# Layer 0 of a graph network: comparands of the one-hots in PSUM, statistics and support products first, biases and diagonal off TensorE

## What was changed

- In every `tensor_tensor` that compares with the counting row 0, 1, 2, ... (the ranking's one-hots, the scatter's lane and block one-hots, the loop's edge one-hots), that row is read from a PSUM bank instead of SBUF: bank 0 for group 0, bank 7 later. The running sum takes its second operand from there too, and the ranking's shift its base. Bank 7 so falls out of the mixer's pair: `attend`, `mlp_out` and `last_out` use one bank and wait for the tile before, not for the one before that. The pick and the scatter's value product still read SBUF twice.
- Ahead of the loop: x is loaded first and the edges behind it; statistics come before the ranking; the 32x32 blocks of the support weight are built by VectorE, not GpSimd; ScalarE copies the flipped tiles out, not VectorE; the scatter of group 0 begins with the 21st support tile, with 6 lane and 4 payload buffers in place of 2 and 2.
- Mixer: the two bias products of one row (`ones` x `b2`, `ones` x `ln2b`) and the product with a diagonal are gone. b2 is added to ln1_b (b1 is corrected for it by four small products, once), ln2's scale and bias are applied by ScalarE while it copies the flipped tile, in two instructions for one, and TensorE flips back by a transpose.

```diff
 # plan()
-        put("last_add", t, s + 8)
+        put("last_add", t, s + 7)
...
 # phase_graph0
+        early_bank, late_bank = m.psum[0], m.psum[7]
+        count_of = lambda bank: bank[:, 0:WIDE]
+        base_of = lambda bank: bank[:, 160:160 + T]
+        first_lane = [low[:, s * PB * P:(s + 1) * PB * P].rearrange("p (u l) -> p u l", u=PB) for s in range(6)]
+        first_pay = [flat[:, s * FPAY:(s + 1) * FPAY] for s in range(4)]
...
 # scalar: support tiles
-            for t in range(T):
-                act.wait_ge(s_supp, t + 1)
-                past(act, s_store[t % 2], 16 * (t // 2))
-                act.activation(flat2(td[t % 2]), second[t % 2][:, 0:C], ACT.Copy).then_inc(s_sup, 1)
+            for t in range(T + 1):
+                if t < T:
+                    act.wait_ge(s_flip, t + 1)
+                    act.activation(xnT[:, :, t * P:(t + 1) * P], halves(first[t % 2][:, 0:C]), ACT.Copy).then_inc(s_xt, 1)
                 if t + 2 < T:
                     support_norm(t + 2)
+                if t > 0:
+                    act.wait_ge(s_supp, t)
+                    past(act, s_store[(t - 1) % 2], 16 * ((t - 1) // 2))
+                    act.activation(flat2(td[(t - 1) % 2]), second[(t - 1) % 2][:, 0:C], ACT.Copy).then_inc(s_sup, 1)
...
 # scalar: last_turn
-                        act.activation(flat2(tc[s]), first[s][:, 0:C], ACT.Copy).then_inc(s_turn2, 1)
+                        for h in range(CH):
+                            ins = act.activation(tc[s][:, h, :], first[s][:, h * P:h * P + P], ACT.Identity,
+                                                 bias=lncol[:, 4, h:h + 1], scale=lncol[:, 3, h:h + 1])
+                        ins.then_inc(s_turn2, 1)
...
 # vector: rank_hot, rank_scan, rank_shift
-                                       m.iota[:, 0:T].unsqueeze(2).to_broadcast([P, T, n]), ALU.is_equal))
+                                       count_of(compare(g))[:, 0:T].unsqueeze(2).to_broadcast([P, T, n]), ALU.is_equal))
-                link(dve.tensor_tensor_scan(count[:, 0:n], onehot[:, 0:n], onehot[:, 0:n], 0.0, ALU.add, ALU.max))
+                link(dve.tensor_tensor_scan(count[:, 0:n], onehot[:, 0:n], count_of(compare(g))[:, 0:1].to_broadcast([P, n]), 0.0, ALU.add, ALU.max))
-                link(dve.tensor_tensor(group_count(g), group_count(g), base.unsqueeze(2).to_broadcast([P, T, n]), ALU.add))
+                link(dve.tensor_tensor(group_count(g), group_count(g), base_of(compare(g)).unsqueeze(2).to_broadcast([P, T, n]), ALU.add))
...
 # vector: perm_lane, perm_block, equal
-                dve.tensor_tensor(lanehot[i % 2], m.iota[:, 0:P].unsqueeze(1).to_broadcast([P, PB, P]),
+                dve.tensor_tensor(lane_of(i), count_of(compare(group_of_batch(i)))[:, 0:P].unsqueeze(1).to_broadcast([P, PB, P]),
...
-                dve.tensor_tensor(hot[b % 3][:, :, :], m.iota[:, 0:P].unsqueeze(1).to_broadcast([P, EB, P]),
+                dve.tensor_tensor(hot[b % 3][:, :, :], count_of(late_bank)[:, 0:P].unsqueeze(1).to_broadcast([P, EB, P]),
...
 # vector: new helper, called after the third part of x
+            def build_support():
+                dve.wait_ge(s_ab, 16 * 8)
+                dve.wait_ge(s_clear, 1)
+                for b in range(4):
+                    q = slice(32 * b, 32 * b + 32)
+                    for col, (part, sign) in enumerate(QUATERNION[b]):
+                        src = slice(32 * part, 32 * part + 32)
+                        for u in range(CH):
+                            dve.tensor_scalar(g_[q, u, u * P + 32 * col:u * P + 32 * col + 32], ab[q, 0, src], float(sign), None, ALU.mult)
+                        ins = dve.tensor_scalar(g_[q, 0, P + 32 * col:P + 32 * col + 32], ab[q, 1, src], float(sign), None, ALU.mult)
+                ins.then_inc(s_built, 1)
...
 # tensor: attend, mlp_out, last_out
-                        past(pe, s_mix2, i - 1)
-                        pe.matmul(second[s][:, 0:C], m.ones[0:1, :], b2[:, :], start=True, stop=False)
-                        for h in range(CH):
-                            pe.matmul(second[s][:, h * P:h * P + P], tc[s][:, h, :], m.ident[:, :], start=False, stop=False)
+                        past(pe, s_mix2, i)
                         pe.wait_ge(s_gelu, i + 1)
                         for h in range(CH):
-                            ins = pe.matmul(second[s][:, 0:C], td[s][:, h, :], w2[:, h, :], start=False, stop=h == CH - 1)
+                            pe.matmul(second[0][:, 0:C], td[s][:, h, :], w2[:, h, :], start=h == 0, stop=False)
+                        for h in range(CH):
+                            ins = pe.matmul(second[0][:, h * P:h * P + P], tc[s][:, h, :], m.ident[:, :], start=False, stop=h == CH - 1)
...
-                        past(pe, s_x2, i - 1)
-                        pe.matmul(second[s][:, 0:C], m.ones[0:1, :], ln2b[:, :], start=True, stop=False)
+                        past(pe, s_x2, i)
                         for h in range(CH):
-                            ins = pe.matmul(second[s][:, h * P:h * P + P], tc[s][:, h, :], diag[:, h, :], start=False, stop=h == CH - 1)
+                            ins = pe.transpose(second[0][:, h * P:h * P + P], tc[s][:, h, :], m.ident[:, :])
```

More of the change, by code:

```diff
@@ L357, in phase_graph0 @@
     s_raw, s_fl, s_turn, s_hid, s_gelu, s_y, s_st2, s_mix2 = m.sems("g0", "raw fl turn hid gelu y st2 mix2")
-    s_raw2, s_fl2, s_turn2, s_y2, s_x2 = m.sems("g0", "raw2 fl2 turn2 y2 x2")
+    s_raw2, s_fl2, s_turn2, s_y2, s_x2, s_fold, s_folded = m.sems("g0", "raw2 fl2 turn2 y2 x2 fold folded")
     s_flat, s_evac, s_achain, s_bvar, s_bstd, s_aff, s_tanh, s_turned, s_whole = m.sems("g0", "flat evac achain bvar bstd aff tanh turned whole")
@@ L363, in phase_graph0 @@
     CHUNKS = 7
+    EARLY = 20
     with ExitStack() as mem, nc.Block() as block:
@@ L402, in phase_graph0 @@
         b1 = sb("mb1", [P, CH])
-        b2 = sb("mb2", [1, C])
-        lncol = sb("lncol", [P, 3, CH])
-        ln2b = sb("ln2b", [1, C])
+        lncol = sb("lncol", [P, 5, CH])
         bncol = sb("bncol", [P, 2, CH])
-        diag = sb("diag", [P, CH, P])
         bd = sb("bd", [P, CH, KVW])
@@ L422, in phase_graph0, with lane_of, flat_pay_of @@
         kv = m.psum[6]
+        early_bank, late_bank = m.psum[0], m.psum[7]
+        count_of = lambda bank: bank[:, 0:WIDE]
+        base_of = lambda bank: bank[:, 160:160 + T]
+        scaled = late_bank[:, C:2 * C]
         earlier_of, total_of, owner_row = perm[:, 0:T], perm[:, 32:32 + T], perm[0:1, 64:64 + WIDE]
         first, second = m.psum[4:6], m.psum[6:8]
+        FIRST = GCOLS[0] // PB
+        FPAY = PB * 2 * GBLK[0]
+        first_lane = [low[:, s * PB * P:(s + 1) * PB * P].rearrange("p (u l) -> p u l", u=PB) for s in range(6)]
+        first_pay = [flat[:, s * FPAY:(s + 1) * FPAY] for s in range(4)]
+        def lane_of(i):
+            return first_lane[i % 6] if i < FIRST else lanehot[i % 2]
+        def flat_pay_of(i):
+            return first_pay[i % 4] if i < FIRST else pay[i % 2]
         def pay_of(i):
             nb = GBLK[group_of_batch(i)]
-            return pay[i % 2][:, 0:PB * 2 * nb].rearrange("p (u a b) -> p u a b", u=PB, a=2)
+            return flat_pay_of(i)[:, 0:PB * 2 * nb].rearrange("p (u a b) -> p u a b", u=PB, a=2)
         def group_of_batch(i):
@@ L434, in _ @@
         def _(sp):
-            for tile, edges in ((src_i, d.src), (dst_i, d.dst), (wcol, d.edge_weight)):
-                sp.dma_start(tile, edges).then_inc(s_edges, 16)
-            for i in (0, 1):
+            for i in (0, 1, 2):
                 g = XPARTS[i]
@@ L442, in _ @@
                 sp.dma_start(ab[32 * b:32 * b + 32, 1, :], d.B).then_inc(s_ab, 16)
+            for tile, edges in ((src_i, d.src), (dst_i, d.dst), (wcol, d.edge_weight)):
+                sp.dma_start(tile, edges).then_inc(s_edges, 16)
             sp.dma_start(w[:, :, :], d.wqkv.rearrange("(h p) o -> p h o", p=P)).then_inc(s_w, 16)
@@ L446, in _ @@
             sp.dma_start(b1[:, :], d.mb1).then_inc(s_w, 16)
-            sp.dma_start(b2[:, :], d.mb2.rearrange("(a c) -> a c", a=1)).then_inc(s_w, 16)
-            for i, v in enumerate((d.ln1_g, d.ln1_b, d.ln2_g)):
+            for i, v in enumerate((d.ln1_g, d.ln1_b, d.mb2, d.ln2_g, d.ln2_b)):
                 sp.dma_start(lncol[:, i, :], v).then_inc(s_w, 16)
-            sp.dma_start(ln2b[:, :], d.ln2_b.rearrange("(a c) -> a c", a=1)).then_inc(s_w, 16)
             for i, v in enumerate((d.bn_w, d.bn_b)):
@@ L467, in _ @@
             c = Chain(pool, s_const)
+            pool.memset(g_[:, :, :], 0.0).then_inc(s_clear, 1)
             c(pool.memset(m.ones[:, :], 1.0))
@@ L479, in _ @@
             c(pool.iota(m.number[:, :], [[0, 1]], base=1, channel_multiplier=1, allow_small_or_imprecise_dtypes=True))
-            pool.memset(g_[:, :, :], 0.0).then_inc(s_clear, 1)
             pool.memset(bd[:, :, :], 0.0).then_inc(s_clear, 1)
             pool.memset(acc[:, :, :], 0.0).then_inc(s_clear, 1)
```

(82 more changed lines are left out.)

## The computation

```
xn = layernorm(x)
support = [C @ A_h, D @ A_h + C @ B_h]        # C, D: halves of xn; A_h, B_h: quaternion blocks of 32x32
out = segment_sum(support[dst] * edge_weight[:, None], src, 3125)
g = tanh(batchnorm(out) * bn_weight + bn_bias)
q, k, v = xn @ Wqkv.T;  q, k = elu(q) + 1, elu(k) + 1          # 8 heads of 32
t = (q @ kv) / (q @ ksum)
x1 = layernorm(t + xn) * ln1_g + ln1_b
h = gelu(x1 @ W1.T + b1);  y = h @ W2.T + b2
x = x + g + (layernorm(y + x1) * ln2_g + ln2_b)
```

## Baseline

| | before |
|---|---|
| time, median of 3 runs | 2068.38 us (2068.22 to 2068.9) |
| profiled execution | 2074.54 us, span 2072.8 us |
| mean granted TensorE clock | 0.879 |
| busy in the span | PE 79%, DVE 54%, ACT 37%, POOL 45% |

### Profiler output for the unedited kernel

One profiled execution on the slowest core, in us unless ns is written; L12 is line 12 of the kernel. 1 busy time (PEld: TensorE's weight loads), 2 busy tenths in 40 slices (PEclk: granted clock), 3 DMA queues, 4 the chain that ended last, 5 costly groups with the idle time before them and its releaser, 6 DMA issues. The chain is left out here.

```text
span 2072.8 us, 31267 instructions
## 1 busy us (share of the span) xinstructions
PE 1638.6 (79%) x8865; PEld 1339.4 (65%) x8866; DVE 1120.6 (54%) x2588; ACT 768.4 (37%) x2439; POOL 929.6 (45%) x1044
## 2 busy tenths in 40 slices
PE   1858679976888999764999999971776938995993
PEld 1737547755776886553999999961443518994883
DVE  7576676678887555666222332316994164444222
ACT  0328547754777666400222332220221213440110
POOL 5278877776777777201333333320444610002551
PEclk9969879988999999856999999995996558996997
DMA  3123342242338433324111111105421311222444
GB/s 104 54 71 87 77 89 85 84 79 72 92 92 206 146 104 100 34 99 158 33 35 36 34 37 34 35 23 163 141 94 34 84 26 61 91 95 94 147 140 162
DMA packets 96099, 177.80 MB, mean 86 GB/s; under 512 B 19925, under 2 KB 64453, under 8 KB 95752
## 3 DMA queue, kind: packets, MB, share of 16 engines
q0 software_dynamic: 37440, 104.85, 19.4%
q1 hardware_dynamic: 56674, 69.97, 10.0%
q10 hardware_dynamic: 1894, 1.89, 0.3%
HBM read 140.57 MB, written 37.91 MB: 86 GB/s over the span
## 5 line engine op out<-in xcount | busy, mean ns | idle before, releaser
L509 POOL DMA_INDIRECT g_rows<-support,g_idx x488 | 559.8, 1147 | 179.8 <-issue 126.2
L953 PE MATMUL bank<-g_rows,g_hot 128*128 128x256 f32 x976 | 291.9, 416 | 89.6 <-DMA g_rows<-support,g_idx 37.8
L734 DVE TENSOR_TENSOR g_acc<-g_acc,bank 128x256 f32 x488 | 204.8, 420 | 153.1 <-PE bank L953 106.1
L953 PEld LDWEIGHTS bank<-g_rows,g_hot 128*128 128x128 f32 x976 | 180.3, 205 | 154.4 <-issue 120.1
L1269 ACT ACTIVATE ex_hs<-bank,ex_b 128x128 f32<-128x128 f32 x456 | 124.1, 383 | 324.5 <-PE bank L1193 324.5
L1193 PEld LDWEIGHTS bank<-ex_xt,ex_w 128*128 128x128 f32 x1824 | 214.3, 193 | 4.7 <-DVE ex_xt L1282 0.9
L1193 PE MATMUL bank<-ex_xt,ex_w 128*128 128x128 f32 x1824 | 214.9, 276 | 1.2 <-DVE ex_xt L1282 1.2
L1333 PE MATMUL bank<-ffn_w,ex_hs 128*128 x912 | 206.1, 379 | 0.0
L916 PE MATMUL bank<-ffn_w 128*128 128x272 f32 (+2 forms) x784 | 192.0, 390 | 14.7 <-ACT ffn_w L557 14.5
L547 ACT ACTIVATE g_hot<-g_hot,g_recw 128x128 f32<-128x128 f32 x488 | 158.5, 391 | 84.1 <-DVE g_hot L728 83.9
L1333 PEld LDWEIGHTS bank<-ffn_w,ex_hs 128*128 128x128 f32 x912 | 168.9, 190 | 20.7
(11 more groups left out here) (338 smaller groups left out, 2688.4 us busy)
## 6 DMA issues: line engine op xcount, KB each, us to landing
ffn_w<-in_f_w SPq DMA_DIRECT2D x16, 1024.0 KB, 11.9
hidden<-rt_ht SPq DMA_DIRECT2D x25, 512.0 KB, 2.6
f_wd<-in_f_wd SPq DMA_DIRECT2D x8, 1024.0 KB, 5.6
g_rows<-support,g_idx POOLq DMA_INDIRECT x488, 2.8
cmb0y<-results SPq DMA_DIRECT2D x10, 640.0 KB, 9.7
graph<-pr_gr SPq DMA_DIRECT2D x25, 132.0 KB, 1.7
support<-g_td SPq DMA_DIRECT2D x25, 128.0 KB, 1.7
normed<-rt_xs SPq DMA_DIRECT2D x25, 128.0 KB, 1.7
```

What stands on the lines that cost most here:

```text
L509: pool.indirect_dma_start(out=rows[j % RING][:, :], out_offset=None, in_=d.support, in_offset=bass.IndirectOffsetOnAxis(ap=idx[:, j:j + 1] ...
L734: dve.tensor_tensor(a, a, out_bank[j % 6].unsqueeze(1), ALU.add).then_inc(s_add, 1)
L953: pe.matmul(out_bank[j % 6], hot[j // EB % 3][:, j % EB, :], rows[j % RING][:, :], start=True, stop=True).then_inc(s_sum, 1)
```

## Expected

The prediction took GpSimd's gathers to bound most stretches of the loop. From 2068 us it took 60 us in the loop and 22 us ahead of it, giving 1986 us, range 1950 to 2025.

## On the chip

The kernel now needs 2.7% less time.

| | before | after |
|---|---|---|
| time, median | 2068.64 us (2068.22 to 2070.18, 4 runs) | 2012.66 us (2012.29 to 2014.68, 4 runs) |
| ratio, 95% interval | | 0.9732 (0.9716 to 0.9747) |
| profiled execution | 2074.54 us, span 2072.8 us | span 2010.6 us |
| first gather starts | 110.2 us | 84.8 us |
| last gather starts | 843.0 us | 788.6 us |

The change took 56 us off. In the profiles the first gather comes 25.4 us sooner and the 488 gathers run from first to last in 703.8 us instead of 732.8, 29.0 us less. The 7.8 us behind the loop lie in phases that the change does not touch, and the profiled execution of before lies 5.9 us above its median; nothing is built on them.

A forecast was written before the change was run, and what follows sets the result against it.

The forecast's parts named there:

- 22 us ahead of the loop: Before the first gather: statistics first and earlier support tiles bring it from 110 us to near 88 us.
- 60 us in it: In the loop: 68 us of the gathers' excess come back, less about 8 us given back near the end.
- How the hold arises: In the loop: gathers take 1.73 us instead of 0.95 when meeting a 1.22 us one-hot with both operands in SBUF.
- the gathers bound most stretches: Inside the loop: GpSimd's gathers set the pace of most stretches, taking 559.8 us for 488.
- the share of their excess that comes back: In the loop: of 98 us that gathers took over their median of 0.946 us, 68 us return.
- Up to 300 us of the span: Early loop: gains of about 10 us up to 160, 4 up to 200 and 14 from 200 to 300.
- The stretch of 400 to 600 us: In the loop: gains of 18 us from 400 to 500 and 8 from 500 to 600, where VectorE is 88% busy.
- From 300 to 400 us: In the loop, where TensorE is 96 to 97% busy: a gain of only 3 us.
- The stretches behind 600 us: Last third of the loop: 11 us gained, made possible by bias products freeing TensorE, 17.4 us for b2 alone.
- the 8 us that the forecast took off: Near the end of the loop: the single bank and ScalarE's doubled scaling give back about 8 us.
- The forecast's way to a slower kernel: Mixer: single bank makes TensorE wait over 1 us on each of 75 tiles, about 2085 us; chance of slower 0.04.

## Afterwards

### Why the forecast was right in sign and range, and where it failed

The forecast was 1986 us, range 1950 to 2025; measured was 2012.66 us. It summed 22 us ahead of the loop and 60 us in it. The loop gave 29.0 us, half of that; the time stayed inside the range because the range was 75 us wide, not because the loop had been read rightly.

**The main cause of the measured gain is the operand in PSUM: some 40 of the 56 us.** With every comparand read from SBUF again and all else as changed, the kernel took 2052.29 us, 0.9941 of before, against 0.9732 for the whole change: 43 us by these ratios, 39 by the profiled spans. Of the profiled time, 33 us lie in the loop and 7 ahead of it. With the one-hots alone in SBUF it took 2043.25 us (0.9888): they carry three quarters. How the hold arises was read rightly. A gather of 0.96 us took 6.66 us beside a running sum of 5.98 us with both operands in SBUF, and 0.96 us beside the same sum with one operand in PSUM. The Trainium skill states it in "SBUF — State Buffer", section "Who interferes with whom": a VectorE instruction with two SBUF inputs contends with a GpSimd instruction that reads SBUF, and whoever comes second waits. The trace agrees: with the comparands in SBUF GpSimd's product, which came 0.17 us behind a lane one-hot, went from 1.47 to 2.38 us, and VectorE's block one-hot, which came behind that product, from 0.95 to 2.23 us. The same section infers that `tensor_tensor` leaves the generation of descriptors alone, since that needs the write side; here the gathers, descriptors and all, were held by exactly such instructions (1.72 us beside a one-hot of 1.22 us, in the kernel with only the one-hots in SBUF), and the measurement decides.

**Ahead of the loop the step was right, its reason half so.** 22 us were forecast from the new order alone; measured were 25.4 us (first gather at 84.8 us instead of 110.2). 18.1 us of them are the order's, since with the comparands in SBUF it came at 92.1 us. The other 7.3 us come from the scatter, where VectorE and GpSimd no longer hold each other up. The forecast used that lock for the gathers only.

**Inside the loop the failed step is that the gathers bound most stretches, and with it the share of their excess that comes back.** They set most of the pace in the first 96 blocks and part of it in the last 128; in between, VectorE's rankings and TensorE set it for long stretches. Of the gathers' 98 us over their median, 68 us were forecast to come back; 87 us vanished from GpSimd's line, but the loop gave 29.0 us. The remaining 59.5 us turned into waits of GpSimd for TensorE (47.7 us before, 107.2 us after).

- Up to 300 us of the span (about block 117) 28 us were forecast and, to block 120, 22.4 came. Blocks 0 to 96 alone gave 30.7 us, and their second half runs at 1.26 us a block, the gathers' own pace. Blocks 96 to 120 gave 8.2 us back: the ranking of a group stands there, 24 blocks take 47.2 us where the gathers alone need 30.3, and with the ranking's first comparison made three times, 6.14 us more of VectorE, they took 6.2 us longer.
- The stretch of 400 to 600 us was forecast to give 26 us and gave 3.4 (blocks 192 to 312: 190.7 us before, 187.3 after). It holds the ranking of the last group, whose five long instructions are 20 us of VectorE (3.06, 5.98, 3.06, 3.07 and 4.93 us in the ranking ahead of it, of the same size). The forecast held back for VectorE only from 500 to 600 us, where it is 88% busy, and not from 400 to 500 us, where it is 74%. But each long instruction stands in one piece ahead of the adds, and TensorE waits up to 5.9 us for one. With the first comparison of this ranking too made three times, blocks 216 to 240 grew by 6.3 us: the ranking is on the path there, and freed gathers only fill the ring sooner.
- From 300 to 400 us (about blocks 120 to 192) 3 us were forecast and 1.3 came. Between the rankings of the last two groups TensorE sets the pace: it was busy for 107.99 of 111 us at a granted clock of 1.00 in these blocks, and 25 small products more, 15.5 us of TensorE, made blocks 96 to 216 17.6 us longer.
- The stretches behind 600 us were forecast to give 11 us, thanks to the bias products taken off TensorE, and gave 1.9 (blocks 312 to the last: 235.6 us before, 233.7 after). The last 128 blocks already ran at 1.29 us a block, where the gathers alone need 0.957 + 0.30 = 1.26. TensorE was busy for 159.96 of 164 us there and still was not the limit: with 50 products of a bias's size put back it is as busy again (159.71 of 163.8 us), and the kernel took 2012.24 us (0.9743), no measurable difference from 0.9732.
- A smaller miss: the gather's median rose from 0.946 to 0.957 us, 5 us over 488.

**Of the 8 us that the forecast took off for the single bank and ScalarE's second instruction, the bank's part is not there.** With two banks for the mixer's last products the kernel took 2010.86 us (0.9741), no faster. The forecast's way to a slower kernel, TensorE waiting for that bank on each tile, is ruled out for those two stages; the attention's product kept its one bank, and what that costs is open. ScalarE's doubled scaling may cost something: with the comparands in SBUF but the mixer as changed, the blocks from 360 to the last took 168.4 us, before 164.1. It was not taken out by itself, so the cause of these 4 us is not shown.

The rest of the change alone beats the kernel before by 12.5 us (2052.29 against 2064.8 us beside it): 18.1 us from the new order, less about 4 us in the loop.

### What to carry to other kernels

While GpSimd issues gathers or computes out of SBUF, give VectorE's two-input instructions one operand in PSUM; a constant row in a bank costs one copy (0.30 us here), and here the many instructions of 1.2 us mattered more than the few long ones. Size the gain by the next limit, block by block: here 87 us freed on one engine were worth 29 us. The mean busy share of an engine says neither that it has room (VectorE at 74% was on the path, in one long piece) nor that it is the limit (TensorE at 97.5% in the last 128 blocks was not); adding work to one engine in that place told both.

### What the runs showed of the hardware that was not expected

- The hold between VectorE and GpSimd works both ways, and each side pays: beside GpSimd's product VectorE's one-hot of 0.95 us took 2.23 us, and the product of 1.47 us took 2.38. The gather of 0.95 us grew to 6.66 us at most.
- TensorE's granted clock fell from 1.00 as its waits for VectorE began at a ranking (busy for 5.70 of 10 us from 200 to 210 us), and was 0.50 (1.2 GHz) from 210 to 220 us, where it waited 4.98 us for VectorE and was busy for 4.85 of 10 us. It was 1.00 in blocks 120 to 192, where it was 97% busy. So a ranking on VectorE costs TensorE twice, by the wait and by slower products behind it (those of two blocks took 2.05 us instead of 1.10). The Trainium skill's page "TensorE: Matmul & The Clock Gate", section "HAM oscillation — how this bites in real kernels", tells of a kernel whose TensorE waits for a DMA at every tile and begins the next tile at the lower clock. The granted clock in the rows agrees, here with waits for VectorE.
- A product of one row (1x128 by 1x256, float32) moved TensorE on by 0.62 us, no less than the block's product of 128 rows just ahead of it (0.60 us, from 744.25 to 744.85 us).
